# Building the residual sum in DRAM with accumulating DMAs instead of on GpSimd

### What is the reference?

```python
def _L0_conv_ref(x, w_qkv, b_qkv, w_out, b_out, gamma1, beta1, gamma2, beta2):
    xp = jnp.transpose(x, (0, 2, 3, 1))
    xn = _layernorm(xp, gamma1, beta1)              # over the 512 channels
    qkv = xn @ w_qkv + b_qkv
    q, k, v = jnp.split(qkv, 3, axis=-1)
    ...                                             # 8 heads of 64 channels
    scores = jnp.einsum('bhqd,bhkd->bhqk', q, k) * scale
    attn = jax.nn.softmax(scores, axis=-1)
    o = jnp.einsum('bhqk,bhkd->bhqd', attn, v)
    o = jnp.transpose(o, (0, 2, 1, 3)).reshape(b, f, t, c)
    o = _layernorm(o, gamma2, beta2)
    o = o @ w_out + b_out
    o = o + xn
    return jnp.transpose(o, (0, 3, 1, 2))

x = x + _L0_conv_ref(_gn(x), ...)                   # _gn: group norm, 32 groups of 16 channels
```

### Which lines change?

At the start, and at the end of each batch but the last for the next one, SyncE issues one DMA of 4 MB that copies x from the input to `z_scratch`, right behind the load of x. Per slice GpSimd, in place of the addition, issues a DMA from `gb` to `z_scratch` that adds to what stands there; the first of a batch waits for the copy. The stores of z from `xb` are gone. What waited for `z_ready` or `z_out` waits for the accumulating DMA of that slice (`z_out[t]`): ScalarE's and VectorE's writes over `gb`, and GpSimd's constant rows over both.

```diff
+        x_copied, z_out, rows_set = sem("x_copied"), [sem(f"z_out{t}") for t in range(NT)], sem("rows_set")
...
                 if u == LOAD_Z:
                     sp.wait_ge(turn_full, slot.h * NT + NT)
-                    sp.wait_ge(z_out, b * (16 * NT) + 16 * NT)
                     for c in range(NK):
                         load_z(b, 0, c)
...
+            def copy_x(b, ahead):
+
+                sp.dma_start(z_dram[bass.ds(b + ahead, 1), :, :, :].rearrange("o p k t -> (o p) k t"),
+                             x_v[bass.ds(b + ahead, 1), :, :, :].rearrange("o p k t -> (o p) k t")).then_inc(x_copied, 16)
+
             load_x(0, 0)
+            copy_x(0, 0)
             for k in range(NK):
                 sp.dma_start(w_all[:, k, 0:3 * C], w_v[:, k, :]).then_inc(w_in[k], 16)
                 sp.dma_start(w_all[:, k, 3 * C:4 * C], wo_v[:, k, :]).then_inc(w_in[k], 16)
...
                 for t in range(NT):
-                    w = slice(t * W, (t + 1) * W)
-                    sp.wait_ge(z_ready, b * NT + t + 1)
-                    sp.dma_start(z_dram[bass.ds(b, 1), :, :, w].rearrange("o p k t -> (o p) k t"), xb[:, :, w]).then_inc(z_out, 16)
-                for t in range(NT):
                     duplicate(b * HEADS, 0, t)
...
                 if not final:
                     sp.wait_ge(pv_done, b * (HEADS * UNITS) + HEADS * UNITS)
                     load_x(b, 1)
+                    copy_x(b, 1)
...
             def add_x(b, t):
                 w = slice(t * W, (t + 1) * W)
                 pool.wait_ge(norm_ready, b * NT + t + 1)
-                nc.gpsimd.tensor_tensor(xb[:, :, w], xb[:, :, w], gb[:, :, w], ALU.add).then_inc(z_ready, 1)
+                if t == 0:
+                    pool.wait_ge(x_copied, b * 16 + 16)
+                nc.gpsimd.dma_start(z_dram[bass.ds(b, 1), :, :, w].rearrange("o p k t -> (o p) k t"), gb[:, :, w],
+                                    accum_op=ALU.add).then_inc(z_out[t], 16)
...
                 for s in range(2):
                     if s == 0:
-                        pool.wait_ge(z_ready, (b + 1) * NT)
+                        for t in range(NT):
+                            pool.wait_ge(z_out[t], b * 16 + 16)
                         pool.wait_ge(xl_ready, (b + 1) * NT)
-                    else:
-                        pool.wait_ge(z_out, (b + 1) * (16 * NT))
...
                 for t in range(NT):
-                    act.wait_ge(z_ready, b * NT + t + 1)
+                    act.wait_ge(z_out[t], b * 16 + 16)
                     act.wait_ge(xl_ready, b * NT + t + 1)
                     qk_halves(b * HEADS, 0, t, b * (HEADS * UNITS), bank=t)
...
                 for t in range(NT):
-                    dve.wait_ge(z_ready, b * NT + t + 1)
+                    dve.wait_ge(z_out[t], b * 16 + 16)
                     qk_remainders(b * HEADS, 0, t, bank=t)
```

More of the change, by code:

```diff
@@ L227, in program @@
         norm_ready, xh_ready, xl_ready = sem("norm_ready"), sem("xh_ready"), sem("xl_ready")
-        z_ready, z_out, rows_set = sem("z_ready"), sem("z_out"), sem("rows_set")
+        x_copied, z_out, rows_set = sem("x_copied"), [sem(f"z_out{t}") for t in range(NT)], sem("rows_set")
         w_in, w_hi, w_lo, w_out = [sem(f"w_in{k}") for k in range(NK)], sem("w_hi"), sem("w_lo"), sem("w_out")
```

### What did one profiled run look like?

The page is one execution under the profiler, slowest core; times in us unless marked ns, Lnnn a source line. Parts: engine busy times, 40 slices in busy tenths (PEclk is TensorE's granted clock), DMA queues, the critical chain, the costliest instruction groups (busy, mean ns, idle before and its releaser), DMA issues. The chain is left out here.

```text
span 3876.6 us, 62339 instructions
## 1 busy us (share of the span) xinstructions
PE 3635.1 (94%) x16432; PEld 2880.3 (74%) x16432; DVE 3223.5 (83%) x5438; ACT 2593.5 (67%) x3802; POOL 2665.0 (69%) x1104
## 2 busy tenths in 40 slices
PE   3999999998899999999889999999988999999988
PEld 1788888876578788887657888887765888888866
DVE  6888888887888888888778888888877888888884
ACT  2577777776367777777636777777753777777773
POOL 5677777785367777777446777777735777777772
PEclk8999999998899999999889999999988999999998
DMA  5221222221422221222142222221223222222122
GB/s 217 63 44 41 50 43 43 44 73 66 132 61 45 49 44 41 43 42 79 68 129 47 45 50 45 50 45 39 74 86 105 48 44 50 44 50 43 39 74 76
DMA packets 326332, 239.48 MB, mean 62 GB/s; under 512 B 225616, under 2 KB 250192, under 8 KB 322896
## 3 DMA queue, kind: packets, MB, share of 16 engines
q1 hardware_dynamic: 325968, 235.29, 23.8%
HBM read 86.02 MB, written 56.62 MB: 37 GB/s over the span
## 5 line engine op out<-in xcount | busy, mean ns | idle before, releaser
L437 POOL TENSOR_TENSOR pl<-probs,ph 128x1024 fp32r<-128x1024 f32 x1024 | 2449.5, 2402 | 864.5 <-ACT ph L548 858.2
L686 DVE TENSOR_REDUCE nm<-ps 128x1 f32<-128x512 f32 x2048 | 1387.8, 684 | 331.1 <-PE ps L997 326.8
L544 ACT ACTIVATE probs<-ps 128x512 f32<-128x512 f32 x2048 | 1109.4, 593 | 408.5 <-PE ps L1046 387.1
L548 ACT ACTIVATE ph<-probs 128x1024 fp32r<-128x1024 f32 x1024 | 1085.9, 1060 | 308.4 <-PE ps L1027 302.1
L1026 PE MATMUL ps<-ph,v_hl 128*128 128x512 f32 x2048 | 826.4, 404 | 39.7 <-ACT ot L524 24.2
L1045 PE MATMUL ps<-q_hh,k_hl 128*128 128x512 f32 x2048 | 815.8, 398 | 4.6 <-ACT probs L544 4.4
L1027 PE MATMUL ps<-pl,v_hl 128*128 128x512 f32 x2048 | 811.6, 396 | 0.0
L1046 PE MATMUL ps<-q_lm,k_h 128*128 128x512 f32 x2048 | 811.4, 396 | 0.0
L997 PE MATMUL ps<-k_hl,q_hh 128*128 128x512 f32 x2048 | 700.5, 416 | 51.7 <-DVE nm L686 27.6
L704 DVE TENSOR_TENSOR ps<-ps,probs 128x512 f32<-128x512 f32 x896 | 619.9, 692 | 34.7 <-ACT probs L544 31.7
L708 DVE TENSOR_TENSOR ps<-ps,probs 128x512 f32<-128x512 f32 x896 | 619.5, 691 | 8.6 <-DVE ps L704 0.5
(11 more groups left out here) (102 smaller groups left out, 2733.4 us busy)
## 6 DMA issues: line engine op xcount, KB each, us to landing
q_hh<-rs SPq DMA_DIRECT2D x224, 128.0 KB, 2.4
k_hl<-rs SPq DMA_DIRECT2D x224, 128.0 KB, 2.4
xb<-in_x_dram SPq DMA_DIRECT2D x16, 1024.0 KB, 8.3
w_halves<-w_scratch SPq DMA_DIRECT2D x128, 128.0 KB, 2.6
z_scratch<-xb SPq DMA_DIRECT2D x16, 1024.0 KB, 4.5
vt<-z_scratch SPq DMA_DIRECT2D x64, 256.0 KB, 3.0
out_dram<-vt SPq DMA_DIRECT2D x64, 256.0 KB, 3.2
k_h<-rs SPq DMA_DIRECT2D x112, 128.0 KB, 2.4
```

What stands on the lines that cost most here:

```text
L437: nc.gpsimd.tensor_tensor(pl[:, u % 2, :], probs[:, u % 2, :], ph[:, u % 2, :], ALU.subtract).then_inc(pl_ready, 1)
L544: e = nc.scalar.activation(probs[:, u % 2, i * W:(i + 1) * W], ps[:, BANK_S[(2 * u + i + 64 * s) % 3], :], ACT.Exp, scale=SCALE).then_inc( ...
L548: nc.scalar.activation(ph[:, u % 2, :], probs[:, u % 2, :], ACT.Copy).then_inc(ph_ready, 1)
L686: nc.vector.tensor_reduce(nm4[:, q % 2, i, kc:kc + 1], ps[:, BANK_MX[n % 2], :], op=ALU.max, axis=AX.X, negate=True).then_inc(mx_free[n % ...
```

### How long did it take before?

| what | before |
|---|---|
| time, median of three runs | 3876.16 us |
| the profiled execution, its own time | 3878.4 us |
| its span | 3876.6 us |
| PE busy | 3635.1 us (94%) |
| DVE busy | 3223.5 us (83%) |
| ACT busy | 2593.5 us (67%) |
| POOL busy | 2665.0 us (69%) |
| GpSimd's additions, line 450 | 16 of 4793 ns |
| stores of z, line 379 | 16 of 1024 KB, 4.5 us to landing |
| loads of x, line 339 | 16 of 1024 KB, 8.3 us to landing |
| reloads of z, line 333 | 64 of 256 KB, 3.0 us to landing |
| stores of the output, line 401 | 64 of 256 KB, 3.2 us to landing |

### What happened to the run time?

The kernel now needs 0.6% more time.

The changed kernel takes 3901.85 us (median of four runs, 3901.26 to 3902.58) against 3877.09 us before on the same chip: ratio 1.006, interval 1.0048 to 1.0072, 24.8 us slower. The profiled execution's span is 3899.6 us against 3876.6 us, 23.0 us more.

The account below looks back on a forecast made before the run. Only the start and batch changes move, bound by SyncE's serial store and z-reload chain and the weight loads. Copy +38 us, additions -24 us: +14 us; a slower copy (four times 4 more) makes +30 us: 3905 us, range 3878 to 3948.

Parts of the forecast that it names:

- the copy takes 10 us at the rate of the load, nearer 14 us by expectation: Start and three batch ends, SyncE's queue: 4.19 MB copy of x at 410 GB/s takes 10 us, expected nearer 14 us.
- The prediction's 38 us at the load's rate: Copy's delay: 28 us over three batch changes, plus 10 us at the start, where it stands ahead of weight loads.
- the 16 us that it added for a slower rate: Four copies of x, each expected to take 4 us more than at the load's rate.
- it is the order in SyncE's queue that makes the others wait: First output store, z reload and, at the start, weight loads stand behind the copy; 9.5 us reaches each next batch.
- the additions that leave GpSimd give VectorE back 8 us a batch, of which some 6 count: VectorE's remainders, beside GpSimd's 16 additions: about 8 us a batch go, TensorE's projections use some 6, 24 us in all.
- the accumulating DMAs cost nothing: Before ScalarE overwrites the tile: last DMA issued near 1050 us, wanted near 1065 us, so up to 15 us each is free.
- the allowance of 15 us each: Time each accumulating DMA may take before ScalarE's overwrite of the tile would have to wait for it.

### Why was the prediction right, and where its terms were off?

The kernel got 24.8 us slower (3877.09 to 3901.85 us); 3905 us was forecast, 3878 to 3948. The forecast added two terms: the delay that the copy of x makes, and the time that VectorE gains when GpSimd's additions are gone. Both had the right sign, and the mechanism was right but for the part of one queue's order. Both were some microseconds off, and the forecast came nearer than its terms.

**The main cause: a 4 MB copy that holds the DMA engines at the one moment when transfers are on the critical path.** It outweighs what the missing additions give back. With the copies moved elsewhere (the first behind the weight stores, the others in pieces of 1 MB into the heads) the changed kernel took 3846.36 us, 55.5 us less. With the copy alone added to the kernel before it took 3920.07 us, 43.3 us more. In the traces the copy costs 11 to 12 us at the start and 10.5 to 14 us at each of the three batch changes. There the first store of the output and the reload of z took 15.35 us in place of 3.26 us, and the chain of stores and reloads behind it, about 3.8 us a step, never makes the time up: VectorE's addition in its last quarter came at 1021.67 us instead of 1004.16 us, 14.0 us later when counted from the batch's end.

**Step: the copy takes 10 us at the rate of the load, nearer 14 us by expectation.** Size partly right. The load had run at 410 GB/s; the copy kept the engines full too (shares of 1.03 and 0.95) but moved 397 and then 320 GB/s, and at the start it delayed the weights by 12.2 us. The prediction's 38 us at the load's rate was too low; the 16 us that it added for a slower rate made 54 us, beside 47 to 48 us in the traces and 43.3 to 55.5 us between the medians.

**Step: it is the order in SyncE's queue that makes the others wait.** Only half right. With the copies issued from ScalarE's queue the kernel took 3883.74 us, 18.1 us less, but in its trace the three batch changes gained only 3.1, 0.4 and 0.0 us; the store and the reload then shared the engines and took 10.05 us, the next pair 7.57 us. So at a batch change most of the cost is that of the engines' time, from either queue. The start gained 8.8 us: GpSimd's weight subtractions came earlier, and only one of the four still ran beside VectorE's group norm. The Trainium skill (DMA: Bandwidth & Descriptors, Queues, rings and completion order) says that each DMA engine takes turns between the queues it has work for, a packet at a time; the trace agrees, since the store and its reload took 10.05 us from another queue than the copy's and 15.35 us from behind it in the same one.

**Step: the additions that leave GpSimd give VectorE back 8 us a batch, of which some 6 count.** Right in kind, 24 us forecast, too small. The remainders are the instructions with which VectorE makes `xl`. The four and the twelve of a batch took 2.73 and 8.03 us in place of 6.98 and 12.37 us, 8.6 us less, and 7.0 us of it count on average: with the copies out of the way the kernel was 30.4 us faster than before (in the trace 8.8 us at the start, 7.4, 5.3 and 6.6 us at the changes). With the additions put back behind the accumulating DMAs it took 3935.18 us, 33.3 us more. The gain is that of the two engines not meeting. With the additions back, VectorE's instruction ahead of the remainders took 7.63 us instead of 0.69 us and the remainders nothing extra, while GpSimd's last addition took 11.07 us, where it had taken 5.04 us before. The Trainium skill (SBUF — State Buffer, SBUF: two separate sides) calls the port pair that the two share an exclusive lock, held for a whole instruction; a VectorE instruction outside the two-port modes takes it only if it has two SBUF inputs, and only against a GpSimd one that reads SBUF. The trace agrees that one engine stands and is not merely slower: the 7.63 us are 0.69 us and a wait until the end of an addition that had started 1.5 us after it.

**Step: the accumulating DMAs cost nothing.** Right for the wait that it looked at. They took a median of 10.3 us for 1 MB, where a plain store of z had taken 4.5 us; the last of the second batch landed near 1077.5 us and was wanted at 1082.5 us, so the allowance of 15 us each had some 5 us left, and no wait of ScalarE or VectorE for one is in the trace. That they cost nothing in any other way is not shown: with the copy, the additions and the accumulating DMAs together the kernel took 3935.18 us, with the copy, the additions and the plain stores 3920.07 us. What those 15.1 us are stays open; the traces place 7.5 us of them at the start and the batch changes.

**The sum.** In the traces the start and the batch changes together grew by 47 us with the copy alone and shrank by 28 us with the additions gone and the copy out of the way, which makes +19 us; with both parts they grew by 20 us, and the heads and the last end by 2.9 us more, where the work is the same. Forecast was 54 less 24, or 30 us: the copy 6 to 7 us too dear, the additions 4 us too cheap, and the two do not cancel but add to some 11 us. That the forecast still came within some 3 us of the measured time (and its +30 us within some 5 us of +24.8 us) is in part luck: the 2.9 us in the heads, and 1.8 us by which the medians differ more than the two profiled spans, are in neither term. At the load's rate alone the forecast would have been 3890 us, too low. By the medians of the single parts (43.3 us of copy less 30.4 us) the sum would be 13 us, not 24.8 us; the comparisons are certain only to some 5 to 7 us each, so the exact size of the copy's part stays open between 43 and 56 us.

### What carries over to other kernels?

Before moving arithmetic into DMAs, ask when their data must move: a transfer that nobody waits for can still cost nearly its full length if it is issued at the moment when a short store or load is on the path (here 10.5 to 14 us for a copy of 4 MB), and another queue helped little at the batch changes (3.1 us at most) while the engines were full. Here the same change with the copy in pieces in the middle of the heads is 30.4 us faster than before instead of 24.8 us slower. And an operation taken off an engine that is idle enough can still pay, when that operation makes an instruction of the engine that matters stand: look for the same instruction with two different durations, and for which instruction of the other engine runs beside the long one.

### What did the runs show of the hardware?

- A DRAM to DRAM copy filled all 16 DMA engines at 397 and 320 GB/s in two successive stretches, against 410 GB/s for the load of x from DRAM to SBUF.
- An accumulating DMA of 1 MB took 10.3 us from issue to landing, against 4.5 us for the plain store of the same size; while some of them ran the engines' share was 1.13 at 202 GB/s (below).
- VectorE and GpSimd kept each other standing for whole instructions: 7.63 us for one of VectorE's that otherwise took 0.69 us, and 11.07 us for an addition on GpSimd that took 4.5 us undisturbed and stood behind twelve instructions of VectorE in a row.
- TensorE's granted clock in the delayed chain: the eight matmuls of one mean took 3.59 us in a stretch with a granted clock of 1.00 (2.4 GHz), and those of the next mean 6.21 us, after TensorE had waited 2.16 us for GpSimd, in a stretch with 0.66, which mixes the two levels. At the second change the same matmuls took 5.38 us, at the third 3.68 us; in the kernel before, and in the changed kernel with the copies moved into the heads, they took 3.68 us each time. So up to 2.5 us of the copy's cost at a change are of this kind.

Busy time by stretch of the kernel after: the slower clock, and the accumulating DMAs.

```profile
1030.30:1040.30 10.00, 9.86 (x26) 5.98 (x27) 3.85 (x4) 0.20 (x1) 3.68 (x3) 0.66 0.33 106
...
1060.30:1070.30 10.00, 8.41 (x22) 5.60 (x23) 9.96 (x16) 6.18 (x10) 2.39 (x2) 0.61 1.13 202
```

Timeline of TensorE in the kernel after, two of these means:

```profile
1021.94 3.59 PE L1149 MATMUL ps<-gb,avg_c 128*128 128x512 f32 x8
...
1030.44 1.87 PE L1158 MATMUL ps<-avg_c,probs 128*128 128x1 f32 x8 [2.16 <-POOL probs L447]
1032.16 6.21 PE L1149 MATMUL ps<-gb,avg_c 128*128 128x512 f32 x8
```
